# A third moving average on TensorE, its strip reloaded in every batch, and the gate product one state step up

### What does this kernel compute?

```python
ctx = causal_ema(x, tau_ctx)
wg = sigmoid(einsum('btc,ec->bte', concatenate([x, ctx], -1), Wg) + bg)
gated = x * wg
h1 = gelu(einsum('btc,hc->bth', x, Wn1) + bn1)
mod = 0.5 + sigmoid(einsum('bth,dh->btd', h1, Wn2) + bn2)          # 8 modulations per token
traces = vmap(lambda tau, m: causal_ema(gated * m[..., None], tau))(tau_raws, moveaxis(mod, -1, 0))
temporal = einsum('dbtc,dc->btc', traces, softmax(blend, axis=0))    # 8 averages, mixed
gate = sigmoid(einsum('btc,ec->bte', temporal, Wtemp) + btemp)
soma = gelu(einsum('btc,ec->bte', x, Wsoma) + bsoma)
out = layernorm(einsum('btc,ec->bte', soma * gate, Wout))
# then, per batch and for each of 16 states: h = dA * h + delta * B * x ; y += C * h
```

### What does the change do?

The number of averages made on TensorE goes from two to three, and of those made by VectorE's scans from six to five, at steps (0), (1, 2), (3), (4) of n = 3, 4, 5, 6. The third strip is built once in the room of `xs`, stored to DRAM, and loaded back at step n = 2 of each batch, before `xs` is written at n = 8; the third turned input lies in `y`. The second gate product and its sigmoid move from n = 2 to n = 1, the mixings of the averages begin at n = 3 and not at n = 4, and the turn of the modulations takes PSUM bank 7 in place of 6.

```diff
-NPE = 2
+NPE = 3
 NSC = NTR - NPE
+        stripd = dram("stripd", [P, T])
 # cond_pe, n == 1
+                def gate_part(j):
+                    product(pe, ps[:, 7, :],
+                            [(Wg[:, i, j * P:(j + 1) * P], x[:, i, :]) for i in range(DC)]
+                            + [(Wg[:, DC + i, j * P:(j + 1) * P], c.cx[:, i, :]) for i in range(DC)], c_gate)
+                pe.wait_ge(c_ctx, DC * (k + 1))
+                if k:
+                    pe.wait_ge(m_sz, JI * k)
+                gate_part(0)
+                pe.wait_ge(c_hg, k + 1)
+                product(pe, ps[0:NTR, 6, :], [(Wn2[:, :], c.h1)], c_md)
+                pe.wait_ge(c_wg, DC * k + 1)
+                gate_part(1)
 # cond_pe, n == 2: the modulations are turned in bank 7, then the two soma products
 # cond_pe, the averages
-            elif n in (4, 5, 6):
-                for e in (2 * (n - 4), 2 * (n - 4) + 1):
-                    if e == 0:
-                        pe.wait_ge(c_tge, 4 * NPE * (k + 1))
+            if n in (3, 4, 5, 6):
+                if n == 3:
+                    pe.wait_ge(c_tge, 4 * NPE * (k + 1))
+                for d in ((), (0,), (1, 2), ())[n - 3]:
+                    if d == 2 and k:
+                        pe.wait_ge(c_str, 16 * (k + 1))
+                    for j in range(DC):
+                        for q in range(T // P):
+                            pe.matmul(ps[:, 6 + j, q * P:T], c.turned[d][:, q, j * P:(j + 1) * P],
+                                      c.strips[d][:, 0:T - q * P], start=False, stop=False)
+                for e in ((0,), (1, 2), (3,), (4,))[n - 3]:
                     pe.wait_ge(c_tr, NSC * k + e + 1)
                     for j in range(DC):
                         ins = pe.matmul(ps[:, 6 + j, :], mix[:, j, NPE + e, :], c.tr[:, e % 2, j, :],
                                         start=(e == 0), stop=(e == NSC - 1))
                     ins.then_inc(c_sum, 1)
-                if n < 6:
-                    for j in range(DC):
-                        for q in range(T // P):
-                            pe.matmul(ps[:, 6 + j, q * P:T], c.turned[n - 4][:, q, j * P:(j + 1) * P],
-                                      c.strips[n - 4][:, 0:T - q * P], start=False, stop=False)
 # cond_act: the second gate sigmoid behind the modulation's sigmoid at n == 1
 # cond_dve
-                for d in ((0,), (1, 2), (3, 4), (5,))[n - 3]:
+                for d in ((0,), (1, 2), (3,), (4,))[n - 3]:
 # ahead_act, n == 8
+                act.wait_ge(c_str, 16 * (k + 1))
 # mixers
+            c.strips += (m.xs[:, 0, :],)
+            c.turned += (y[:, :, :].rearrange("p a (s c) -> p (a s) c", c=D),)
 # mixers, SyncE, first batch
-                    spread_mod(sp, c, 0, range(NSC))
+                    spread_mod(sp, c, 0, range(2))
+                    sp.wait_ge(f.su, f.steps - 1)
+                    sp.dma_start(stripd[:, :], c.strips[2]).then_inc(c_str, 16)
+                    spread_mod(sp, c, 0, range(2, NSC))
 # mixers, SyncE, each state step
+                            if n == 2 and kc is not None:
+                                sp.wait_ge(s_acc, NS * b + 1)
+                                sp.dma_start(c.strips[2], stripd[:, :]).then_inc(c_str, 16)
```

More of the change, by code:

```diff
@@ L359, in build @@
         c_mst, c_mb = sem("cond_mod_stored", stage), [sem(f"cond_mod_spread_{i}", stage) for i in range(2)]
+        c_str = sem("cond_strip_moved", stage)
         s_strip, c_mp, c_mt, c_gd, c_tgp, c_tge = (
@@ L747, in cond_pe @@
                 product(pe, ps[0:HN, 6, :], [(Wn1[:, i, :], x[:, i, :]) for i in range(DC)], c_h1)
-            if n == 2:
+                def gate_part(j):
[5 more added lines that the diff above has]
+                    pe.wait_ge(m_sz, JI * k)
@@ L749, in cond_pe @@
+                gate_part(0)
[3 more added lines that the diff above has]
+                gate_part(1)
+            elif n == 2:
                 pe.wait_ge(c_ms, k + 1)
-                pe.matmul(ps[:, 6, 0:T // P * NTR], mean[:, :], ones[:, 0:T // P * NTR], start=True, stop=False)
+                pe.wait_ge(c_wg, DC * (k + 1))
+                pe.matmul(ps[:, 7, 0:T // P * NTR], mean[:, :], ones[:, 0:T // P * NTR], start=True, stop=False)
@@ L751, in cond_pe @@
                 for q in range(T // P):
-                    ins = pe.matmul(ps[:, 6, q * NTR:(q + 1) * NTR], c.small[0:NTR, q * P:(q + 1) * P], ident[0:NTR, 0:NTR],
+                    ins = pe.matmul(ps[:, 7, q * NTR:(q + 1) * NTR], c.small[0:NTR, q * P:(q + 1) * P], ident[0:NTR, 0:NTR],
                                     start=False, stop=(q == T // P - 1))
                 ins.then_inc(c_mp, 1)
[L755 to L769, removed]
+                product(pe, ps[:, 6, :], [(Wsoma[:, i, 0:P], x[:, i, :]) for i in range(DC)], c_soma)
                 pe.wait_ge(c_mt, k + 1)
-                product(pe, ps[:, 6, :], [(Wsoma[:, i, 0:P], x[:, i, :]) for i in range(DC)], c_soma)
-                pe.wait_ge(c_wg, DC * (k + 1))
                 product(pe, ps[:, 7, :], [(Wsoma[:, i, P:2 * P], x[:, i, :]) for i in range(DC)], c_soma)
@@ L829, in cond_act @@
                 act.activation(c.small[0:NTR, :], ps[0:NTR, 6, :], ACT.Sigmoid, bias=bn2[:, :]).then_inc(c_ms, 1)
+                gate_part(1)
             elif n == 2:
+                act.wait_ge(c_mp, k + 1)
+                act.activation(modT[:, :, :], ps[:, 7, 0:T // P * NTR].rearrange("p (q d) -> p q d", d=NTR)[:, :, 0:NPE],
+                               ACT.Copy).then_inc(c_mt, 1)
                 for j in range(DC):
@@ L869, in cond_dve @@
                     dve.wait_ge(c_gd, k + 1)
-                for d in ((0,), (1, 2), (3, 4), (5,))[n - 3]:
-                    dve.wait_ge(c_mb[d % 2], 8 * NSC * k + 16 * (d // 2 + 1))
+                for d in ((0,), (1, 2), (3,), (4,))[n - 3]:
+                    dve.wait_ge(c_mb[d % 2], 16 * ((NSC + 1 - d % 2) // 2) * k + 16 * (d // 2 + 1))
                     ch.all_but(0)
@@ L1161, in _ @@
                                 sp.dma_start(x1d[k], xm[:, :, :]).then_inc(r_out, 16)
-                            if n in (3, 4, 5) and kc is not None:
-                                spread_mod(sp, c, kc, ((2,), (3, 4), (5,))[n - 3])
+                            if n in (3, 4) and kc is not None:
+                                spread_mod(sp, c, kc, ((2,), (3, 4))[n - 3])
+                            if n == 2 and kc is not None:
+                                sp.wait_ge(s_acc, NS * b + 1)
+                                sp.dma_start(c.strips[2], stripd[:, :]).then_inc(c_str, 16)
                             if n == 9 and k is not None:
```

### Where does the old version spend its time?

How to read it: one execution, slowest core, us unless ns; L and a number is a source line. 1 busy time by engine, 2 the same in 40 slices (tenths; PEclk the granted TensorE clock), 3 DMA queues, 4 the chain that set the end, 5 groups by cost and what they waited for, 6 DMA issues and landing times. The chain is left out here.

```text
span 3836.9 us, 37072 instructions
## 1 busy us (share of the span) xinstructions
PE 3422.2 (89%) x11132; PEld 1774.1 (46%) x11133; DVE 2315.1 (60%) x2830; ACT 1535.9 (40%) x2898; POOL 643.8 (17%) x767
## 2 busy tenths in 40 slices
PE   7798888888888886679979999999999999987996
PEld 3334343434343432256644444444444444445775
DVE  4799999999999999722213352535353444433334
ACT  3554545454545453123314242323333232322443
POOL 0000202020202020233310020201102020205772
PEclk9899999999999998889989999999999999998998
DMA  2222222222222223332230000010101010036557
GB/s 77 60 73 77 79 78 80 81 80 80 80 81 78 80 73 108 102 135 67 65 128 1 21 35 26 29 37 18 47 8 55 1 55 1 32 128 205 157 157 266
DMA packets 157911, 291.42 MB, mean 76 GB/s; under 512 B 27600, under 2 KB 84560, under 8 KB 156624
## 3 DMA queue, kind: packets, MB, share of 16 engines
q1 hardware_dynamic: 129216, 225.01, 18.4%
q0 software_dynamic: 20352, 57.17, 4.1%
q10 hardware_dynamic: 8208, 7.54, 0.6%
HBM read 196.00 MB, written 93.64 MB: 75 GB/s over the span
## 5 line engine op out<-in xcount | busy, mean ns | idle before, releaser
L1194 PE MATMUL ps<-hs,ident 128*128 128x512 f32 x1024 | 538.9, 676 | 196.4 <-DVE hs L1315 196.4
L1309 DVE TENSOR_TENSOR_SCAN hs<-dA,hs 128x2048 f32<-128x2048 f32 x128 | 565.6, 4419 | 6.7
L425 POOL COPY rows<-slot 128x64 f32<-128x64 f32 x48 | 13.7, 317 | 2765.2 <-DVE new_pl L562 2739.5
L1874 PE MATMUL ps<-pT,V 128*128 128x512 f32 x1024 | 450.7, 593 | 0.9 <-DVE pT L2042 0.9
L1194 PEld LDWEIGHTS ps<-hs,ident 128*128 128x128 f32 x1024 | 215.5, 217 | 493.8 <-issue 270.5
L1259 ACT ACTIVATE dA<-dl,w_An 128x511 f32<-128x511 f32 x512 | 325.9, 709 | 289.7 <-DVE hs L1309 289.2
L1301 DVE TENSOR_TENSOR hs<-u,bb 128x2048 f32<-128x2048 f32 x128 | 292.5, 2285 | 2.0 <-PE ps L1194 1.8
L1874 PEld LDWEIGHTS ps<-pT,V 128*128 128x128 f32 x1024 | 189.6, 190 | 221.1 <-issue 214.8
L1315 DVE TENSOR_TENSOR hs<-hs,cb 128x2048 f32<-128x2048 f32 x128 | 290.1, 2267 | 0.0
L1444 POOL DMA_INDIRECT slots<-og,idt x232 | 242.5, 1045 | 259.0 <-DVE og L1532 197.2
L421 POOL DMA_INDIRECT sorted<-rows,new_pl x192 | 275.1, 1433 | 63.7 <-issue 44.8
(11 more groups left out here) (347 smaller groups left out, 5348.2 us busy)
## 6 DMA issues: line engine op xcount, KB each, us to landing
bb<-bcd SPq DMA_DIRECT2D x128, 256.0 KB, 3.6
cb<-bcd SPq DMA_DIRECT2D x128, 256.0 KB
xg<-sorted SPq DMA_DIRECT2D x232, 136.0 KB, 2.1
slots<-zeros SPq DMA_DIRECT2D x136, 128.0 KB, 2.3
qrg<-slots SPq DMA_DIRECT2D x32, 512.0 KB, 16.6
W0u<-modd SPq DMA_DIRECT2D x48, 256.0 KB, 3.4
rg<-slots SPq DMA_DIRECT2D x32, 256.0 KB, 4.9
w_Lr<-in_Lora SPq DMA_DIRECT2D x8, 576.0 KB, 3.9
```

What stands on the lines that cost most here:

```text
L1194: ins = pe.matmul(ps[:, j, :], ident[:, :], m.hs[:, N % 3, j, :], start=False, stop=(N % NS == NS - 1))
L1309: dve.tensor_tensor_scan(state, m.dA[:, N % 2].rearrange("p j t -> p (j t)"), state, 0.0, ALU.mult, ALU.add).then_inc(s_h, 1)
L1874: ins = pe.matmul(ps[:, 6 + j, :], V[:, m, h * D + j * P:h * D + (j + 1) * P], pT[:, i % 2, h % 2, m, :], start=(h == 0 and m == 0), stop= ...
```

### How fast was the old version?

| | before |
|---|---|
| median of three runs | 3836.4 us (3832.23 to 3839.97) |
| the profiled execution: its time, its span | 3839.18 us, 3836.9 us |
| mean granted TensorE clock | 0.953 of full speed |
| TensorE (PE) busy | 3422.2 us, 89% |
| VectorE (DVE) busy | 2315.1 us, 60% |
| ScalarE (ACT) busy | 1535.9 us, 40% |
| GpSimd (POOL) busy | 643.8 us, 17% |

### What was expected?

VectorE's queue was taken to bound the scan stage. About 52 us go (24.9 average, 16.0 gate wait, 11 mixing wait), 5 us come back for new short waits: 47 us less, 3789 us, range 3775 to 3812.

### Did it help?

Change in run time: -0.96%.

| | before | after |
|---|---|---|
| median | 3836.4 us (3832.09 to 3839.97, five runs) | 3798.97 us (3795.48 to 3800.12, five runs) |
| the profiled execution: its time, its span | 3839.18 us, 3836.9 us | 3795.48 us, 3793.6 us |
| mean granted TensorE clock | 0.953 | 0.961 |

The ratio is 0.9904 with a 95% interval of 0.9894 to 0.9915: some 37 us less, where 47 us were forecast; 3799 lies inside the range of 3775 to 3812.

A forecast was written before the change was run, and what follows sets the result against it.

The forecast's parts named there:

- VectorE's queue bounds the stage: Between 150 and 1600 us VectorE, busy 1380 of 1450 us, sets the end; TensorE, busy 1229, has about 15% to spare.
- The removed average gives 24.9 us: In seven of eight batches VectorE's scan stage loses one average of 3.56 us (gated product, two scans): 24.9 us less.
- The mixings a step up give 11 us: TensorE's first mixing, now ahead of the state sum, saves 11 of the 12.8 us that VectorE's third scan waits.
- The gate product a step up gives 16.0 us: The gated input's seven waits for the second gate sigmoid, 16.0 us in all, go as product and sigmoid move ahead.
- 5 us for new short waits: Taken back from the gain for new short waits on a fuller TensorE and waits reappearing one place later: 5 us.
- The first batch, ahead of any state step, keeps its time: The first batch, averaged before any state step, was to take as long: TensorE gets more there, VectorE less.
- TensorE gets 33 us more and stays under VectorE; the strip's reload costs nothing: TensorE gains 4.7 us per batch, 33 over seven, reaching 1262 of some 1400 us; strip loaded well ahead of use.
- The strongest way out that was forecast: TensorE over two state steps behind around averages; VectorE waits every batch, 71 us come against 52: 3855 us; slower 0.05.

### Why was the prediction right in direction and range, and 10 us too far?

The main cause of the measured gain of 37 us is the pair of two parts: the third average on TensorE, and the first mixing a state step up, ahead of the state sum. Neither carries it alone. Runs of the parts gave:

| | mixings at step 4 | mixings at step 3 |
|---|---|---|
| two averages on TensorE, gate product at step 2 | 1 (the kernel before) | 0.9964 (0.9950 to 0.9978) |
| three averages, gate product at step 2 | 1.0000 (0.9990 to 1.0009) | 0.9903 (0.9886 to 0.9919) |
| two averages, gate product at step 1 | not tried | 0.9973 (0.9962 to 0.9984) |
| three averages, gate product at step 1 | 1.0002 (0.9992 to 1.0011) | 0.9904 (0.9894 to 0.9915), the change |

With the mixings where they were, the third average is worth 0; with the mixings up it is worth 0.9903 against 0.9964, 23 us (3796.7 against 3819.6), near the 24.9 us of work that it takes off VectorE.

- **VectorE's queue bounds the stage.** Right. Its busy share there was 95% before, and the gain came as less work and fewer waits on it. The Trainium skill ("Perfetto Trace Analysis", section Optimization Strategy) advises, once it is known which engine to optimise, to find the gaps on that engine and the semaphore that each waits for. The traces here agree, and the run with the third average alone shows why the gaps have to be followed beside the work: 24.9 us of work went, and 25.0 us came back, 17.9 as waits on VectorE in the scan stage and 7.1 ahead of it.
- **The removed average gives 24.9 us.** Right in size, in this company only. Alone it gave nothing (3835.3 against 3835.1 us), for several reasons at once. The third set of turns pushes the first mixing back: VectorE's third scan waited 25.1 us for it over the stage against 12.8 before. The state sums were waited for 10.0 us more, most of it behind products that ran at a lower clock (last section), the gate sigmoid 3.0 us more, and the first state scan began 7.1 us later; the wait for the last gate became 7.4 us less. That these add up to just the work saved is chance.
- **The mixings a step up give 11 us.** Right in mechanism, too small: the wait of 12.8 us went, and with it that for the last gate, 8.9 us, since only one mixing is left at step 6. (The third average alone, which also leaves one there, took that wait down to 1.5 us too.) With two averages on TensorE the move alone earned 14 us.
- **The gate product a step up gives 16.0 us.** Half right. The wait for the sigmoid did go. But the product, 3.6 us of TensorE's queue, now stands ahead of a state sum, which VectorE waits for two operations later: 1.8 us of such waits before, 19.9 after. With the gate product put back the kernel took 3796.7 us against 3799.0, the two waits being 16.9 and 0.7 us then. The move earned nothing in any of three pairs: with two averages and the mixings up the kernel took 3826.7 us with it and 3819.6 without, with three and the mixings at step 4 it took 3836.5 and 3835.3.
- **5 us for new short waits.** This is the term that was mis-sized: it was 18.1 us for the state sums and 1.6 at the gating product.
- **The first batch, ahead of any state step, keeps its time.** This step failed. VectorE has no state scans to work on there and waits for TensorE's chain: 10.4 us for the first mixings and 13.2 for the last gate after, against 4.8 and 8.8 before. The first state scan began 5.4 us later; with the third strip's products left out in the first batch alone it began 4.0 us earlier again. How the 5.4 us divide is less sure: with the gate product put back the scan began 2.2 us earlier than in the changed kernel, third strip and all, and each of these marks is from one trace.
- **TensorE gets 33 us more and stays under VectorE; the strip's reload costs nothing.** Right in the two conclusions, too large in the size. From the first state scan to the last gating product TensorE was busy 1245.7 us before and 1256.4 after, 10.8 us more for 196 more matmul records, at a granted clock of 0.93 and then 0.95. No wait of TensorE for the reloaded strip shows; in the first batch that has it, it was issued at 162.5 us and used at 204, and it landed 4.4 us after its issue (median of seven).

The sum by the runs: 24.9 + 16.0 + 12.8 + 8.9 = 62.6 us go, 18.1 + 1.6 + 5.4 = 25.1 us come, 37.5 us net. The prediction had 52 and 5. The 8.9 us it did not know of hid half of what it set too low, and that was luck. The 37.5 us also meet the 37 of the medians better than they should: the terms are read from the two profiled executions, which are 43 us apart. Of the rest, 2.2 us lie behind the stage, 1.5 in other short waits of it, and some 2 us of it no row explains.

The strongest way out that was forecast, TensorE falling behind by whole state steps, did not occur: but for the last gating product (8.0 us after, 6.4 before) VectorE never waited longer than 3.5 us for a state sum, and what there was of it is the wait for the state sums above.

### What carries over to other kernels?

Moving work from the bounding engine to one with 15% to spare was worth that work here only when the result that the bounding engine waits for did not stand behind the new work in the other's queue: look up which result frees its buffers, and put that one first. A wait taken away by moving an operation up the queue can be paid again by what it now stands in front of, as 16.0 us were by 18.1 here, so follow the next operation in line before counting the gain. A stage's lead-in, where the same work runs without its usual company, can be bound by another engine and is to be summed by itself.

### What did the runs show of the hardware?

TensorE's granted clock entered the waits. In the kernel with the third average alone, the products that follow the layer's normalisation begin after an idle stretch and take 8.83 us; in the kernel with the third average and the mixings up, the gate product at step 2, which does the same work, 7.13 us. First the kernel with the third average alone, then the other (start, duration):

```profile
619.61 8.83 PE L390 MATMUL ps<-y,w_Win 128*128 128x512 f32 x16 [2.08 <-DVE y L898]
```

```profile
601.62 7.13 PE L390 MATMUL ps<-y,w_Win 128*128 128x512 f32 x16 [2.08 <-DVE y L898]
```

The wait ahead of them is the same, 2.08 us, and TensorE's busy time in the 25 us before nearly so (20.05 and 20.60 us). The granted clock was 0.83 over the ten microseconds from 619 in the first and 1.00 over those from 601 in the second, so a part of the first group ran at the lower level of 1.2 GHz. From there on TensorE's work lies 1.7 us later against VectorE's than in the second kernel, and four state steps later VectorE waits 1.58 us for a state sum, which the second kernel lacks:

```profile
663.30 2.29 DVE L1315 TENSOR_TENSOR hs<-u,bb 128x2048 f32<-128x2048 f32 x1 [1.58 <-PE ps L1208]
```

The pair goes together throughout. With the third average alone, six of the seven batches have the 8.83 us group, and each of the six has such a wait behind it, 9.4 us of the 11.8 in all. With the mixings up and the gate product at step 2 no batch has either; the changed kernel has each once, at 1156.63 and 1200.33 us. So the order of the queue moved the clock as well, and some 9 of the 38.6 us between those two kernels came by that way; why the clock was lower in one order and not in the other, these traces do not show. The Trainium skill ("TensorE: Matmul & The Clock Gate", Part 1) says that a monitor sets the clock to one of two levels by how busy TensorE has lately been. The trace agrees as far as the lower level follows an idle stretch, but equal gaps did not bring equal clocks here.

The same holds at the end of a batch, where TensorE idles between state sums. With the moves alone, one such sum took 6.76 us, and VectorE's gating product waited 2.40 us for it; in the changed kernel such a sum took 5.40 us and the wait was 1.04. The granted clock was 0.69 from 668 to 690 us in the first, 0.84 from 660 to 682 in the second. Waits of 2.30 to 2.40 us at that product come in four batches of the kernel with the moves alone. Its executions at a mean clock of 0.954 took 3818.0 to 3821.8 us, about the 3819.6 of the kernel with the mixings alone, and those at 0.949 or 0.950 took 3826.7 to 3830.2. So its smaller gain goes with the clock; it was not tried by itself.
